# An A bank in the second slot of each pair, waits for single PSUM banks, and lookups moved on GpSimd

### Which function is being tuned?

```python
def _cin_layer(x0, xk, W, b):
    out = jnp.einsum('bhd,bmd,shm->bsd', xk, x0, W) + b[None, :, None]
    return jax.nn.relu(out)
x1 = _cin_layer(x0, x0, W1, b1)     # W1 (128, 39, 39)
x2 = _cin_layer(x0, x1, W2, b2)     # W2 (128, 128, 39)
z = concatenate([x1.sum(-1), x2.sum(-1)], -1)
h = concatenate([z, dense_ctx], 1)
h = maximum(h @ W_top1 + b_top1, 0); h = maximum(h @ W_top2 + b_top2, 0); y = h @ W_top3
```

### Which lines change?

`ORDER` is changed: the first A entry of a pair stands in the second slot in place of the third. A semaphore `s_y_first` tells that the bank of sub 0 is filled, beside `s_y` for sub 1; TensorE waits for the release of each sub's bank by itself. ScalarE drains all fields of sub 0 and then all of sub 1, instead of alternating; VectorE still alternates. From pair 4 on GpSimd issues two more lookups before `middle_fields` and none after `four_to_two(then, 3, 2, 8)` and `last_two`.

```diff
-ORDER = "DDADDADDAD"
+ORDER = "DADDDADDAD"
...
+CALM = 4
...
-        def drained(n):
+        def drained(n, sub=1):
             kind, p, j = BANKS[n]
-            if kind == "L":
-                return s_fy, last_count(j)
-            return (s_stt, stt_count(p, j)) if kind == "D" else (s_fy, act_count(p, j))
+            if kind == "D":
+                return s_stt, stt_count(p, j) - (1 - sub)
+            count = last_count(j) if kind == "L" else act_count(p, j)
+            return s_fy, count - (1 - sub) * len(fields(kind, j))
...
+                    calm = p >= CALM
...
+                    look_ahead(2 if calm else 0)
                     if then < PAIRS:
                         middle_fields(then)
...
                         four_to_two(then, 3, 2, 8)
-                    look_ahead(1)
+                    look_ahead(0 if calm else 1)
                     if then < PAIRS:
                         last_two(then)
-                    look_ahead(1)
+                    look_ahead(0 if calm else 1)
...
-                    act.wait_ge(s_y, nth + 1)
-                    for k, m in enumerate(fields("A", j)):
-                        for sub in range(2):
+                    for sub in range(2):
+                        act.wait_ge(s_y if sub else s_y_first, nth + 1)
+                        for k, m in enumerate(fields("A", j)):
                             nc.scalar.activation(fy[:, p % 2, sub, m - MD, :], ...
...
-                        dve.wait_ge(s_y, nth + 1)
                         for k, m in enumerate(fields("D", j)):
                             for sub in range(2):
+                                if k == 0:
+                                    dve.wait_ge(s_y if sub else s_y_first, nth + 1)
...
-                    if nth >= RING:
-                        pe.wait_ge(*drained(nth - RING))
...
                     for sub in range(2):
...
+                        if nth >= RING:
+                            pe.wait_ge(*drained(nth - RING, sub))
                         nc.tensor.matmul(y, x1h[:, t % 2, at], w2h[:, cols], start=True, stop=False)
...
-                    mm.then_inc(s_y, 1)
+                        mm.then_inc(s_y if sub else s_y_first, 1)
```

More of the change, by code:

```diff
@@ L348, in cin_tower @@
         s_x1l = sem("s_x1l")
+        s_y_first = sem("s_y_first")
         s_y = sem("s_y")
@@ L581, in last_scaled_fields @@
                     act.wait_ge(s_fsum, ADDS_PER_PAIR * p)
-                    act.wait_ge(s_y, nth + 1)
-                    for k, m in enumerate(fields("L", j)):
-                        for sub in range(2):
+                    for sub in range(2):
+                        act.wait_ge(s_y if sub else s_y_first, nth + 1)
+                        for k, m in enumerate(fields("L", j)):
                             nc.scalar.activation(fy[:, (p - 1) % 2, sub, m - MB * D_LAST, :],
```

### What did one profiled run look like?

The page is one execution under the profiler, slowest core; times in us unless marked ns, Lnnn a source line. Parts: engine busy times, 40 slices in busy tenths (PEclk is TensorE's granted clock), DMA queues, the critical chain, the costliest instruction groups (busy, mean ns, idle before and its releaser), DMA issues.

```text
span 1190.4 us, 18921 instructions
## 1 busy us (share of the span) xinstructions
PE 1157.1 (97%) x4942; PEld 895.8 (75%) x4942; DVE 1073.1 (90%) x3821; ACT 689.8 (58%) x2167; POOL 898.6 (75%) x930
## 2 busy tenths in 40 slices
PE   6999999999999999999999999999999999999997
PEld 3677777777777777777777777777777777877776
DVE  4679888999999999999999779999999999999976
ACT  3664555656655655665665546566666665666533
POOL 6899988888888888888887767888887455544532
PEclk9999999999999999999999999999999999999998
DMA  6111111111111111111111111111111000000000
GB/s 197 8 7 7 7 7 6 7 6 7 6 6 7 7 6 7 7 6 7 7 7 6 6 6 6 6 6 7 7 7 5 1 1 1 1 1 1 1 1 1
DMA packets 170379, 11.98 MB, mean 10 GB/s; under 512 B 163631, under 2 KB 169263, under 8 KB 170142
## 3 DMA queue, kind: packets, MB, share of 16 engines
q1 hardware_dynamic: 160029, 8.13, 7.7%
q0 software_dynamic: 10240, 2.64, 2.8%
HBM read 8.31 MB, written 0.00 MB: 7 GB/s over the span
## 4 chain that ended last, share of the span: by engine, by line
PE 66%; ACT 13%; DVE 13%; issue 5%; POOL 3%; DMA 0%; POOLq 0%; ACTq 0%; SPq 0%; DVEq 0%
PE ps L931 18%; PE ps L932 16%; PE ps L935 16%; DVE acc L813 11%; ACT fy L574 9%; PE ps L965 3%; PE ps L885 3%; PE ps L903 3%; PE ps L898 2%; PE ps L899 2%; PE ps L901 1%; ACT ps L607 1%; POOL looked L442 1%; ACT zh L606 1%; PE ps L873 1%
## 5 line engine op out<-in xcount | busy, mean ns | idle before, releaser
L813 DVE SCALAR_TENSOR_TENSOR acc<-ps,e,acc 128x128 f32<-128x128 f32 x3186 | 846.9, 343 | 67.3 <-PE ps L935 61.9
L451 POOL TENSOR_TENSOR fy<-fy 128x512 f32<-128x512 f32 (+1 forms) x256 | 403.0, 1574 | 192.2 <-ACT fy L574 184.4
L931 PE MATMUL ps<-w2h,x1h 128*128 128x512 f32 (+1 forms) x1280 | 526.0, 411 | 14.8 <-DVE acc L813 7.4
L935 PE MATMUL ps<-w2h,x1l 128*128 128x512 f32 (+1 forms) x1280 | 494.5, 386 | 0.5 <-DVE x1l L760 0.5
L932 PE MATMUL ps<-w2l,x1h 128*128 128x512 f32 (+1 forms) x1280 | 495.0, 387 | 0.0
L574 ACT ACTIVATE fy<-ps,e 128x128 f32<-128x128 f32 x1536 | 417.2, 388 | 90.3 <-PE ps L935 89.0
L442 POOL DMA_INDIRECT looked<-in_table,rows x320 | 308.2, 963 | 58.4 <-POOL fy L451 25.5
L931 PEld LDWEIGHTS ps<-w2h,x1h 128*128 128x128 f32 x1280 | 240.7, 188 | 116.7 <-DVE acc L813 34.7
L935 PEld LDWEIGHTS ps<-w2h,x1l 128*128 128x128 f32 x1280 | 240.2, 188 | 49.8 <-DVE x1l L760 0.9
L932 PEld LDWEIGHTS ps<-w2l,x1h 128*128 128x128 f32 x1280 | 240.8, 188 | 46.7 <-issue 7.6
L606 ACT ACTIVATE zh<-ps 128x512 fp32r<-128x512 f32 x156 | 96.4, 618 | 228.8 <-PE ps L885 228.8
(11 more groups left out here) (93 smaller groups left out, 665.6 us busy)
## 6 DMA issues: line engine op xcount, KB each, us to landing
e<-looked SPq DMA_DIRECT2D x360, 5.0 KB, 1.9
looked<-in_table,rows POOLq DMA_INDIRECT x320, 2.4
e<-looked SPq DMA_DIRECT2D x120, 4.5 KB, 1.9
w_st<-in_w SPq DMA_DIRECT2D x1, 1728.0 KB, 10.4
wt_sb<-in_wt SPq DMA_DIRECT2D x2, 512.0 KB, 4.2
w_st<-in_w SPq DMA_DIRECT2D x1, 768.0 KB, 6.5
w_sb<-in_w1a SPq DMA_DIRECT2D x1, 448.0 KB, 3.2
w1b_sb<-in_w1b SPq DMA_DIRECT2D x1, 448.0 KB, 3.9
```

The source lines that it names most:

```text
L451: nc.gpsimd.tensor_tensor(out, a, b, ALU.add).then_inc(s_fsum, 1)
L813: nc.vector.scalar_tensor_tensor(acc[:, sub, :] if m < fields("D", last)[-1] else y, y, emb(p, sub, m), acc[:, sub, :] if m else fsum[:, p ...
L931: nc.tensor.matmul(y, x1h[:, t % 2, at], w2h[:, cols], start=True, stop=False)
L935: mm = nc.tensor.matmul(y, x1l[:, t % 2, at], w2h[:, cols], start=False, stop=True)
```

### What were the times without the change?

| | |
|---|---|
| time, median of 3 (range) | 1193.34 us (1191.97 to 1194.17) |
| profiled execution: time, span | 1192.16 us, 1190.4 us |
| PE busy | 1157.1 us (97%) |
| DVE busy | 1073.1 us (90%) |
| ACT busy | 689.8 us (58%) |
| POOL busy | 898.6 us (75%) |
| chain that ended last | PE 66%, ACT 13%, DVE 13%, issue 5%, POOL 3% |
| mean granted TensorE clock | 0.997 |

### What did the forecast say?

The prediction took TensorE to bound the kernel nearly everywhere, with VectorE close behind. Of about 35 us of bank-reuse stalls it counted under half, 15 us off 1193.3, giving 1178 us, between 1163 and 1193.

### Did it help?

Change in run time: -3.2%.

| | before | after |
|---|---|---|
| time, median (range), 8 runs each | 1192.34 us (1191.50 to 1194.17) | 1153.98 us (1153.32 to 1154.74) |
| ratio, 95% interval | | 0.9676 (0.9665 to 0.9686) |
| span of the profiled execution | 1190.4 us | 1151.3 us |

The kernel is 38.4 us faster, 3.2%. The lines of the page of after that answer to the table of before, and the group that answers to the earlier trace rows: busy time of the engines, the chain that ended last, and groups with busy us, mean ns and idle time before them (L931, L935 and L813 of before are L941, L945 and L823 here).

What follows compares the result with a forecast made beforehand.

Steps and rivals of the forecast that it cites:

- TensorE sets the time and is held at bank reuse: TensorE's refills of banks: three stalls of some 0.4 us per tile, about 35 us over 30 tiles.
- ScalarE's stall goes: Refill behind ScalarE's eight scalings, 0.39 us: should go, with start 0.69 us earlier and first bank freed about 1.1 us earlier.
- The new order takes the run of three VectorE banks from the end of a pair: End of a pair, where VectorE is latest: the three D banks move away, an A bank replaces the awaited D1.
- VectorE gains only one operation: VectorE's draining alternates between an entry's two banks, so its first bank is freed only one operation, 0.24 us, earlier.
- GpSimd's sums come earlier: GpSimd's sums, for which VectorE waited 8.3 us, come earlier; no separate gain was given.
- VectorE is close to full itself, so I count under half: Whole kernel: with VectorE nearly full, under half of about 35 us of stalls is won, 15 us.
- The way to a slower kernel: Even pairs: VectorE idles 0.8 us per tile at the square's low part, adding 24 us: 1205 us; slower, chance 0.14.

### Why the time fell, and why the forecast was too small

**The main cause.** TensorE no longer stands still when it comes back to a PSUM bank. Before, the delays at the first matmuls of the banks came to 38.9 us in 26 of the 32 tiles, and now to 8.3 us (4.5 us of both stand behind short matmuls and are no stalls); that difference, scaled to all tiles, is 37.7 of the measured 38.4 us. A typical tile takes 33.50 us in place of 34.87. The largest part comes from the waits for single banks (each of an entry's two banks is reported full, drained and refilled by itself, and ScalarE drains one and then the other): alone they saved 20.6 us, and added to the new order 25.7 us (1180.63 to 1154.94). Most of that is the release of ScalarE's banks one by one: with those entries released as a whole again, and VectorE's too, the kernel took 1170.8 us, against 1155.3 us with VectorE's alone. The second part is the arrival of GpSimd's sum (`fsum`) ahead of VectorE's first operation of a pair. Either of two pieces of the change brings that, the new order or the moved lookups: with each of them alone the 8.3 us that VectorE had waited for the sum were gone. So they do not add up:

| pieces of the change | us faster than before |
|---|---|
| moved lookups | 6.5 |
| new order | 12.7 |
| waits | 20.6 |
| waits and moved lookups | 36.6 |
| waits and new order | 38.4 |
| all | 38.4 |

**Point by point.** The forecast said faster, 1178 us, with a range from 1163 to 1193; the time was 1154.

- *TensorE sets the time and is held at bank reuse, about 0.4 us at a time, three times a tile, some 35 us in all.* Right in kind and in size, though there were four main places and not three: in 26 tiles of before the delays came to 38.9 us, of which 30.6 us went with the change, 37.7 us when scaled to all pairs.
- *ScalarE's stall goes, since it starts earlier and frees its first bank halfway.* The outcome is right, and half of the reason. The stall was 0.36 us at the second slot of even pairs, and it is gone. With the eight scalings released together it came back, 0.51 us between two starts in place of 0.23. The earlier start did nothing there: ScalarE comes to these banks from a square, over 1 us after both are full, and with both engines made to start late this stall did not return. Freeing the first bank early did it, and a little was enough: the refill was 0.28 us late, and with ScalarE alternating, which frees that bank one scaling of 0.27 us early, the kernel was only 4.8 us slower.
- *The new order takes the run of three VectorE banks from the end of a pair.* Right, but it was not needed: the order alone saved 12.7 us and halved the stalls behind VectorE (25.1 to 13.3 us), yet the other pieces without it took 1156.5 us, not clearly more than the whole change.
- *VectorE gains only one operation, so its stalls stay in part.* Here the size was wrong, and the forecast left out that VectorE, too, may start on the first filled bank. The waits alone cut VectorE's stalls in odd pairs from 16.1 to 3.4 us. Which part of the waits did that in the old order was not tried by itself. In the new order VectorE's later release of its first bank showed no clear cost (1155.3 us), and starting both engines late cost 4.9 us, with 2.8 us more stalls behind VectorE in the 26 tiles.
- *GpSimd's sums come earlier, against 8.3 us of waits.* The mechanism was right, and the size was not a fixed 8.3 us: with the waits in place and nothing done for the sums, VectorE waited 17.1 us for them, 0.98 us in one pair where it had been 0.38, and curing that by the lookups was worth 16.2 us in the old order. In the new order, where nothing waited for the sum, moving the lookups brought nothing beyond the intervals.
- *VectorE is close to full itself, so I count under half: 15 us.* This is the step that failed. Before, VectorE was busy 192.15 of 200 us between 300 and 500 us. That leaves 3.9%, some 1.3 us in a tile of 34.87, and the forecast's own stalls came to 1.2 us a tile: there was room to lose all of them, and no reason to halve. After the change VectorE is busy 198.80 of the 200 us and TensorE 199.57. That the tile shrank by just about VectorE's idle time is partly chance, since it was TensorE's own work, matmul behind matmul, that set the new 33.50 us. The halving put no number to "close to full"; without it the sum stood at about 35 us, or 1158 us, against the measured 38.4 and 1154.
- *The way to a slower kernel: VectorE idles at the square's low part, now after the first D entry.* With the order alone VectorE's waits there did rise, from 6.4 to 13.5 us over the kernel, and the kernel was 12.7 us faster all the same. With the whole change they were 10.5 us, while the stalls of TensorE behind VectorE fell from 25.1 to 7.5 us in the 26 tiles, of which 4.5 us are the short matmuls.

The pieces help each other because the waits are in a ring. A single cure lets TensorE run on to the next late party: with the waits alone the stalls behind VectorE in even pairs rose from 5.6 to 16.0 us, and with the order alone those behind ScalarE stayed. Only when ScalarE's release and GpSimd's sum were both on time did TensorE's matmuls follow each other, and then it did not matter which of two ways had brought the sum.

**Busy shares.** TensorE showed 97% before and 98% after, and hides the cause. The Trainium skill, "Perfetto Trace Analysis", section "Identifying the Most-Contended Engine", says that matmul busy time is a poor measure since matmuls are pipelined, and that the busy share of the weight loads is a better one. This trace agrees as far as the change goes: between 300 and 500 us matmul busy time rose by 1.6%, weight-load time by 5.8% (154.95 to 163.88 us) and the number of matmuls by 4.4%. But after the change the weight loads are busy 82% of that stretch, while the matmuls start at their regular spacing nearly everywhere; so the 18% are not room for more. A weight load takes 188 ns on average and the next matmul starts 229 ns after the last, which makes 82%. The same section calls occupancy a fair measure for VectorE. The trace agrees there too: 96.1% before, 99.4% after, with 4.7% more operations.

**What stays open.** All pieces of 1 to 2 us (the order on top of waits and lookups, VectorE's release by single banks) are inside the intervals. The lookups on top of the new order without the waits were not tried, nor the early start of ScalarE and of VectorE apart, nor the release of VectorE's banks in the old order.

### What carries over to other kernels?

Where one engine fills a ring of buffers that others drain, measure the stall by the spacing of starts, tile by tile, and name who is late at each place; the sum of the stalls is what can be won, and the idle time of the next engine in line, taken as a number, says whether it can be won in full; neither is a guess of "half". Release and fill single banks rather than pairs, and let the draining engine finish one bank before it turns to the next: a pair released as a whole cost 15.5 us here for ScalarE's three entries in ten. For VectorE's seven, which alternate between the banks, it cost nothing clear.

When one wait is removed, ask which party was only just on time, and look at what it does right before its result: a lookup of 0.95 us ahead of a sum of 0.76 us cost 6.5 us at first and 16 us once the waits for whole entries were gone. Pieces that cure the same lateness must not be added up.

### What did the runs show of the hardware?

In these traces a matmul of 512 columns that had to wait lasts 0.50 us in place of 0.39, and the one behind it starts 0.34 us later in place of 0.23. So a stall costs 0.11 us over its own wait, even one so short that no idle time is shown: the refill that came only 0.04 us late still lasted 0.50 us. Further semaphore increments, one for each bank in place of one for two, cost nothing that the spacing shows: it stayed at 0.23 us.
